# Linear attention on one core: the key-value product as four column tiles and the numerator as four row tiles, in place of two column tiles and a full-array product

**Profiler page.** The page is one execution under the profiler, slowest core; times in us unless marked ns, Lnnn a source line. Parts: engine busy times, 40 slices in busy tenths (PEclk is TensorE's granted clock), DMA queues, the critical chain, the costliest instruction groups (busy, mean ns, idle before and its releaser), DMA issues.

```text
span 515.3 us, 9108 instructions
## 1 busy us (share of the span) xinstructions
PE 506.8 (98%) x3308; PEld 440.9 (86%) x3308; DVE 432.0 (84%) x1004; ACT 228.2 (44%) x384; POOL 80.3 (16%) x65
## 2 busy tenths in 40 slices
PE   9999999999999999999999999999999999999996
PEld 5887888878889898888988889898888988889885
DVE  6877889788888888888887889888888887887996
ACT  4665435254442535435354442535435354442443
POOL 0220021101112110121101212110121101212102
PEclk9999999999999999999999999999999999999999
DMA  8402251443515335261443515235260453415102
GB/s 325 165 2 83 83 183 46 141 163 122 204 44 184 97 122 204 81 203 45 161 162 122 204 44 183 98 122 204 81 209 35 163 163 122 163 43 175 70 1 83
DMA packets 48303, 65.76 MB, mean 128 GB/s; under 512 B 2976, under 2 KB 32416, under 8 KB 48288
## 3 DMA queue, kind: packets, MB, share of 16 engines
q1 hardware_dynamic: 48144, 65.29, 36.2%
q10 hardware_dynamic: 144, 0.26, 0.1%
HBM read 35.14 MB, written 23.07 MB: 113 GB/s over the span
## 4 chain that ended last, share of the span: by engine, by line
DVE 33%; issue 32%; DMA 14%; PE 11%; POOL 6%; ACT 3%; DVEq 0%; POOLq 0%
DMA wd_raw<-x_way 9%; POOL rstd L274 6%; DMA x_way<-wu_raw 6%; DVE att L550 4%; DVE r L634 4%; DVE wg_raw L703 3%; DVE st L573 3%; DVE r L621 3%; DVE rden L536 3%; DVE h L506 3%; PE up_ps L897 3%; PE gate_ps L897 3%; PE abcd_ps L897 2%; DVE x1T_lo L499 2%; DVE wu_raw L703 2%
## 5 line engine op out<-in xcount | busy, mean ns | idle before, releaser
L335 ACT ACTIVATE silu<-gate_ps 128x512 f32<-128x512 f32 x95 | 55.2, 587 | 91.8 <-PE gate_ps L897 91.4
L330 ACT ACTIVATE h_hi<-h 128x512 fp32r<-128x512 f32 (+1 forms) x97 | 60.8, 628 | 72.5 <-DVE h L506 71.9
L506 DVE SCALAR_TENSOR_TENSOR h<-up_ps,silu 128x512 f32<-128x512 f32 x95 | 65.3, 688 | 27.4 <-ACT silu L335 26.7
L274 POOL TENSOR_TENSOR rstd<-ve,minus_half 128x4 f32<-128x4 f32 (+2 forms) x37 | 39.7, 1072 | 275.5 <-DVE ve L585 275.5
L897 PE MATMUL gate_ps<-x1T_hi,wg_hi 128*128 128x512 f32 x192 | 75.3, 392 | 0.3
L897 PE MATMUL gate_ps<-x1T_lo,wg_hi 128*128 128x512 f32 x192 | 75.1, 391 | 0.0
L897 PE MATMUL up_ps<-x1T_hi,wu_hi 128*128 128x512 f32 x192 | 75.1, 391 | 0.0
L897 PE MATMUL up_ps<-x1T_lo,wu_hi 128*128 128x512 f32 x192 | 74.8, 390 | 0.0
L499 DVE TENSOR_TENSOR h_lo<-h,h_hi 128x512 fp32r<-128x512 f32 (+1 forms) x97 | 65.1, 672 | 1.0 <-ACT h_hi L330 0.9
L290 POOL TENSOR_TENSOR xb<-x_raw,bias_sb 128x1024 f32<-128x1024 f32 x16 | 39.3, 2458 | 156.0 <-DVE den L533 138.3
L327 ACT ACTIVATE kv<-abcd_ps 128x512 f32<-128x512 f32 x55 | 32.9, 601 | 58.8 <-PE abcd_ps L897 58.8
(11 more groups left out here) (170 smaller groups left out, 1071.0 us busy)
## 6 DMA issues: line engine op xcount, KB each, us to landing
x_raw<-x_tok SPq DMA_DIRECT2D x16, 512.0 KB, 5.9
out<-out_sb SPq DMA_DIRECT2D x15, 512.0 KB, 2.6
xT_raw<-x_chan SPq DMA_DIRECT2D x14, 512.0 KB, 6.4
x_way<-wu_raw SPq DMA_DIRECT2D x28, 256.0 KB, 2.1
wd_raw<-x_way SPq DMA_DIRECT2D x28, 256.0 KB, 2.9
att_way<-wg_raw SPq DMA_DIRECT2D x28, 256.0 KB, 2.1
wkv_raw<-att_way SPq DMA_DIRECT2D x28, 256.0 KB, 3.1
x<-r SPq DMA_DIRECT2D x14, 512.0 KB, 4.5
```

The source lines that it names most:

```text
L274: nc.gpsimd.tensor_tensor(rs[:, tiles], ve[:, tiles], minus_half[:, tiles], ALU.pow).then_inc(rs_ok, 1)
L330: nc.scalar.activation(dst, src, ACT.Copy).then_inc(ok, 1)
L335: nc.scalar.activation(silu[:, j % 2, :], gate_ps[bank_of(b, j)][:], ACT.Silu, scale=WSCALE).then_inc(silu_ok[j], 1)
L506: nc.vector.scalar_tensor_tensor(out=h[:, j, :], in0=up_ps[bank_of(b, j)][:], scalar=WSCALE, in1=silu[:, j % 2, :], op0=ALU.mult, op1=ALU. ...
```

**Starting point.**

| what | value |
|---|---|
| time, median of 3 | 517.93 us (517.56 to 518.36) |
| profiled execution, its own time | 517.39 us |
| span of its trace | 515.3 us |
| PE busy | 506.8 us, 98% |
| PE weight loads busy | 440.9 us, 86% |
| VectorE busy | 432.0 us, 84% |
| ScalarE busy | 228.2 us, 44% |
| GpSimd busy | 80.3 us, 16% |
| granted TensorE clock | 0.999 of full speed |

**Computes.**

```python
def attn(x, qkv_weight, proj_weight, proj_bias):
    qkv = jax.nn.relu(jnp.einsum('bnc,oc->bno', x, qkv_weight)).reshape(B, N, 3, H, D)
    q, k, v = (qkv[:, :, 0], qkv[:, :, 1], qkv[:, :, 2])
    v_pad = jnp.concatenate([v, jnp.ones((B, N, H, 1))], axis=-1)
    vk = jnp.einsum('bnhe,bnhd->bhed', v_pad, k)
    vk_q = jnp.einsum('bhed,bnhd->bnhe', vk, q)
    y = (vk_q[..., :D] / (vk_q[..., D:] + 1e-15)).reshape(B, N, C)
    return jnp.einsum('bnc,oc->bno', y, proj_weight) + proj_bias

def ffn(x, w_gate, w_up, w_down):          # integer weights, scaled by 1/127
    h = silu(x @ wg.T) * (x @ wu.T)
    return h @ wd.T

x = layernorm(x + attn(x, ...))
x = layernorm(x + ffn(x, ...))
```

**Modification.**

- `vk_of` works on groups of 32 channels (4 heads) in place of 64: four column tiles at columns 0, 32, 64 and 96, each with 32 stationary columns and 34 moving ones (32 values and two ones). It issues twice as many matmuls.
- `vk` is stored compactly: 36 columns (32 of the numerator, 4 denominators) for each channel, its own group alone. A mask `own` for this form is built once by GpSimd at the start. The masked copy of VectorE becomes two operations over 128 partitions in place of three.
- `num_of` takes 32 channels of queries and the 36 columns of `vk` on the same 32 partitions, on a row tile of the array at rows 0, 32, 64 or 96. It issues four times as many matmuls. Row tile g writes to PSUM bank g; before, token tile t had bank t.
- The reads of the numerator and denominator on VectorE follow the new layout, with the same number of elements.

```diff
-HP = P // 2
-VW = HP + 2
-NW = P + HH
+GC = 32
+NGC = P // GC
+GH = GC // HD
+VW = GC + 2
+NW = GC + GH
...
-        kv = sb("kv", [P, NT, 4 * KC, VW])
+        kv = sb("kv", [P, NT, 2 * KC * NGC, VW])
...
-        num_ps = abcd[:, :, 0:KC * NW].rearrange("p t (k n) -> p t k n", k=KC)
+        num_ps = abcd[:, :, 0:NT * KC * NW].rearrange("p g (t k n) -> p t k g n", t=NT, k=KC)
...
             pool.wait_ge(pool_consts_ok, 1)
+            pool.wait_ge(consts_in, 16)
+            for g in range(NGC):
+                rows = slice(g * GC, (g + 1) * GC)
+                nc.gpsimd.tensor_copy(own[rows, 0:GC], hblock[rows, rows]).then_inc(own_ok, 1)
+                pool.wait_ge(own_ok, 2 * g + 1)
+                nc.gpsimd.tensor_copy(own[rows, GC:NW], hcol[rows, g * GH:(g + 1) * GH]).then_inc(own_ok, 1)
+                pool.wait_ge(own_ok, 2 * g + 2)
...
-                relu(kv[:, t, :, 0:HP], bank.rearrange("p (n c) -> p n c", c=HP), kv_ok[t])
+                relu(kv[:, t, :, 0:GC], bank.rearrange("p (n c) -> p n c", c=GC), kv_ok[t])
...
-                for half in range(2):
-                    rows = slice(half * HP, (half + 1) * HP)
-                    nc.vector.tensor_tensor(vk[rows, :, rows], vkv[rows, :, 0:HP],
-                                            hblock[rows, rows].unsqueeze(1).to_broadcast([HP, KC, HP]), ALU.mult)
-                nc.vector.tensor_tensor(vk[:, :, P:NW], vkv[:, :, HP:HP + 1].to_broadcast([P, KC, HH]),
-                                                   hcol.unsqueeze(1).to_broadcast([P, KC, HH]), ALU.mult).then_inc(vk_ok, 1)
+                nc.vector.tensor_tensor(vk[:, :, 0:GC], vkv[:, :, 0:GC],
+                                        own[:, 0:GC].unsqueeze(1).to_broadcast([P, KC, GC]), ALU.mult)
+                nc.vector.tensor_tensor(vk[:, :, GC:NW], vkv[:, :, GC:GC + 1].to_broadcast([P, KC, GH]),
+                                        own[:, GC:NW].unsqueeze(1).to_broadcast([P, KC, GH]), ALU.mult).then_inc(vk_ok, 1)
...
-                        att[:, t, :].rearrange("p (k n e) -> p k n e", k=KC, e=HD),
-                        num_ps[:, t, :, 0:P].rearrange("p k (n e) -> p k n e", e=HD),
-                        rden[:, t, :].rearrange("p (k n) -> p k n", k=KC).unsqueeze(3).to_broadcast([P, KC, HH, HD]),
-                        ALU.mult)
+                        att[:, t, :].rearrange("p (k g u e) -> p k g u e", k=KC, g=NGC, e=HD),
+                        num_ps[:, t, :, :, 0:GC].rearrange("p k g (u e) -> p k g u e", e=HD),
+                        rden[:, t, :].rearrange("p (k g u) -> p k g u", k=KC, g=NGC)
+                        .unsqueeze(4).to_broadcast([P, KC, NGC, GH, HD]), ALU.mult)
...
             def vk_of(b, bank=CC):
 
                 pe.wait_ge(kv_ok[NT - 1], b + 1)
+
                 for k in range(KC):
                     for t in range(NT):
-                        for half in range(2):
-                            n = 2 * k + half
-                            vk_mm_last = mm(bank[half * HP:(half + 1) * HP, k * VW:(k + 1) * VW],
-                                            kv[:, t, n, 0:HP], kv[:, t, 2 * KC + n, :],
-                                            start=t == 0, stop=t == NT - 1, tile_position=(0, half * HP))
+                        for g in range(NGC):
+                            n = NGC * k + g
+                            vk_mm_last = mm(bank[g * GC:(g + 1) * GC, k * VW:(k + 1) * VW],
+                                            kv[:, t, n, 0:GC], kv[:, t, KC * NGC + n, :],
+                                            start=t == 0, stop=t == NT - 1, tile_position=(0, g * GC))
                 vk_mm_last.then_inc(vk_mm, 1)
 
             def num_of(b, q=qT):
 
                 pe.wait_ge(vk_ok, b + 1)
                 pe.wait_ge(q_ok[KC - 1], b + 1)
+
                 for t in range(NT):
                     for k in range(KC):
-                        last = mm(abcd[:, t, k * NW:(k + 1) * NW], q[:, k, t * P:(t + 1) * P], vk[:, k, :],
-                                  start=True, stop=True)
+                        for g in range(NGC):
+                            rows = slice(g * GC, (g + 1) * GC)
+                            last = mm(num_ps[:, t, k, g, :], q[rows, k, t * P:(t + 1) * P], vk[rows, k, :],
+                                      start=True, stop=True, tile_position=(g * GC, 0))
                 last.then_inc(num_mm, 1)
```

More of the change, by code:

```diff
@@ L64, in build @@
         hcol = consts[:, 2 * P:]
+        own = sb("own", [P, NW])
         bias_sb = sb("bias_sb", [P, C])
@@ L132, in build @@
         squares_ok, flag_mm, flag_ok = signals("squares_ok", 3), signal("flag_mm"), signal("flag_ok")
-        ones_ok, pool_consts_ok, warm_ok = signal("ones_ok"), signal("pool_consts_ok"), signal("warm_ok")
+        ones_ok, own_ok, pool_consts_ok, warm_ok = signal("ones_ok"), signal("own_ok"), signal("pool_consts_ok"), signal("warm_ok")
         xT_in, x_in, stored = signal("xT_in"), signal("x_in"), signal("stored")
@@ L533, in att_of @@
                 nc.vector.tensor_scalar(
-                    den[:].rearrange("p t (k n) -> p t k n", k=KC), num_ps[:, :, :, P:NW], DEN_EPS, None, ALU.add).then_inc(den_ok, 1)
+                    den[:].rearrange("p t (k g u) -> p (t k) g u", k=KC, g=NGC),
+                    num_ps[:, :, :, :, GC:NW].rearrange("p t k g u -> p (t k) g u"), DEN_EPS, None, ALU.add).then_inc(den_ok, 1)
                 dve.wait_ge(den_ok, b + 1)
@@ L543, in att_of @@
                                 att[:, t, k * P:(k + 1) * P].rearrange("p (u e j) -> p j u e", j=NG, e=HD),
-                                num_ps[:, t, k, 0:P].rearrange("p (j u e) -> p j u e", j=NG, e=HD),
+                                num_ps[:, t, k, :, 0:GC].rearrange("p j (u e) -> p j u e", e=HD),
                                 rden[:, t, k * HH:(k + 1) * HH].rearrange("p (j u) -> p j u", j=NG)
@@ L667, in _ @@
             minus_hi(wkv_lo[:], wkv_raw[:], wkv_hi[:]).then_inc(wkv_lo_ok, 1)
-            nc.vector.memset(kv[:, :, :, HP:VW], 1.0)
-            for half in range(2):
-                nc.vector.memset(vk[half * HP:(half + 1) * HP, :, (1 - half) * HP:(2 - half) * HP], 0.0)
+            nc.vector.memset(kv[:, :, :, GC:VW], 1.0)
             nc.vector.memset(ones_col[:], 1.0).then_inc(ones_ok, 1)
@@ L678, in _ @@
             minus_hi(wp_lo[:], wp_raw[:], wp_hi[:]).then_inc(wp_lo_ok, 1)
-            dve.wait_ge(consts_in, 16)
             dve.wait_ge(wu_in, 16)
@@ L683, in _ @@
             minus_hi(wu_lo[:], wu_raw[:], wu_hi[:]).then_inc(ffn_lo_ok[1], 1)
+            dve.wait_ge(own_ok, 2 * NGC)
             vk_of(0, A)
```

**Effect.** The kernel needs nearly the same time, 0.48% less.

The kernel with the change takes 515.66 us (median; 514.64 to 520.03) against 518.27 us before (517.56 to 519.19): ratio 0.9952, 95% interval 0.994 to 0.9965, or 2.6 us less. The profiled execution of the change took 520.03 us with a span of 517.9 us; it lost its time in the first 130 us. There a GpSimd addition and a VectorE subtraction started together and the subtraction took 3.94 us in place of 1.76; TensorE then had only 0.24 us of work between 20 and 22 us, and its granted clock was 0.55 and 0.60 of full speed, partly at the 1.2 GHz level, in the two stretches from 24 to 26 and 26 to 28 us, where it was 1.00 in the kernel before. Only its later stretches are compared here.

The account below looks back on a forecast made before the run. TensorE was taken to bound the stretch, busy 98% of the span. Terms of -0.25, +0.3 and +0.5 gave about +0.55 us a batch, +9 us over 16 batches: 527 us, range 509 to 556.

Parts of the forecast that it names:

- The sign: Whole kernel: slower, about +0.55 us a batch, with chance 0.68 of slower by over 0.2% and 0.27 of faster.
- the keys-by-values term: `vk_of`: at an estimated 22 ns a pair it takes 1.4 + 0.2 us, 0.5 us more a batch.
- The numerator: the pace: `num_of`: a 128-column query load keeps about 104 ns; four row tiles fully overlapped give 26 ns a pair.
- the term built on it: `num_of`: 64 pairs take 1.7 us where 1.95 us stood, a gain of 0.25 us a batch.
- The change of tiling: Around `num_of`: switching to row tiles and back costs an estimated 0.3 us a batch, as around `vk_of`.
- The worry that only neighbours overlap: `num_of`: a query load then costs 52 ns, the stage 3.4 us, the time about 550 us; no separate chance given.
- Every microsecond that TensorE gains or loses counts: Stretch of `vk_of` and `num_of`: TensorE, busy 98%, bounds it, so its gains and losses count once a batch, 16 times.
- what VectorE saves in the masked copy is off the path: Masked copy before `num_of`: it ends at 402.74 us, while the first down tile covers it to 403.36; no gain.

**Why the prediction was wrong.**

**The main cause.** The change made the kernel 2.6 us faster through two things that had to come together. The four column tiles take 0.38 us a batch from TensorE, of which the row tiles give back 0.15; and the new mask tile, declared ahead of the staging buffers, moves these by 160 bytes, so that they start at a multiple of 256 bytes, and the way of x1 through memory and back gets 0.1 to 0.2 us shorter. The change with the mask tile moved behind the buffers took 517.94 us, ratio 0.9992 (0.9981 to 1.0003) to the kernel before. The kernel before with an unused tile in the mask's place took 517.51 us, ratio 0.9985 (0.9976 to 0.9994). The change has both, and 515.66 us, ratio 0.9952. The reason that they need each other: beside TensorE's loop of 30.94 us a batch runs another, 22.98 us on VectorE from the denominators to the transpose of x1 (2.76 of them waits for ScalarE and GpSimd), and then 7.8 us for x1 to go to memory and come back, rounded, up to the next denominators. That is about 30.8 us, only 0.14 us under TensorE's. A shorter TensorE alone runs into it (30.81 us a batch with the old addresses), and shorter transfers alone leave TensorE at 30.93. With the new addresses the second loop falls to about 30.55 us (30.53 measured with half of each query load left out), and the 30.71 us that the change leaves to TensorE set the pace. The 0.13 us a batch that a shorter TensorE still gains with the old addresses are lost again in the first batches, as told below.

**The sign: the keys-by-values term.** The prediction put `vk_of` at an estimated 22 ns for each pair of load and matmul, 1.6 us in place of 1.08, half a microsecond of loss a batch. It measured 8.7 ns a pair and 0.70 us, a gain of 0.38. This step alone turns the sum: -0.25 + 0.3 + 0.5 = +0.55 us a batch was forecast, and with the measured term it would have been -0.33. No row stands behind the 22 ns; they lie close to the 28 ns between the loads of the two column tiles, as if these were the price of an instruction. But the 28 ns fit what a 64-column load or a 66-column stream costs (64 x 0.8 = 52 ns, with 0.8 ns a column from loads of 64 and 128 columns that last 138 and 190 ns; 66 x 122 / 144 = 56 ns, from the numerator's 122 ns for 144 columns), shared by two tiles; with half the columns and twice the tiles, a quarter of 28, 7 ns, was the number to start from, and 8.7 came out.

The Trainium skill, "TensorE: Matmul & The Clock Gate", section "Back-to-back issue gap", gives a floor of about 25 ns for an isolated matmul of few columns; this case's trace, with 64 pairs that rotate over four column tiles, is at 8.7 ns for each pair, and the measurement decides.

**The numerator: the pace held, the sum by luck.** The prediction took a load of 128 columns to occupy its row tile for about 104 ns whatever its rows, and a quarter of that, 26 ns a pair, as the pace of four row tiles. The trace has 26.9 ns. With 64 of the 128 stationary columns it was 14.1 ns and the stage 1.07 us, and with 18 of the 36 moving columns it stayed at 26.9. But the term built on it missed: a gain of 0.25 us was forecast for the stage, 1.7 us in place of 1.95, and it measured 1.92 against 1.86, 0.06 more, since the 64 pairs take 1.72 us and the last one another 0.2 us before down's next matmul starts. The change of tiling was put at 0.3 us and measured 0.09. The two misses, 0.31 and 0.21 us, nearly cancel: the forecast had +0.05 us a batch and it measured +0.15. So row tiles for this product gain less in pace (26.9 ns x 64 against 122 ns x 16) than they lose around it. The row tiles with the two column tiles of before made the kernel 0.31% slower (ratio 1.0031, 1.0018 to 1.0044), and that kernel already had the new addresses. The worry that only neighbours overlap, and that a pair would cost 52 ns, was unfounded.

**"Every microsecond that TensorE gains or loses counts" was wrong for gains.** It rested on TensorE's 98% busy time. With the column tiles alone, at the old addresses, 0.13 of TensorE's 0.38 us showed in the steady batch and none in the time: 518.11 us, ratio 0.9998. Gate and up stretched from 10.91 to as much as 11.44 us, with waits on `h`, VectorE's product of gate and up. When half of each query load was left out, TensorE needed another 0.85 us a batch less and the batch fell by 0.19. For losses the step holds: the row tiles alone cost 0.15 us a batch on TensorE, and the batch grew by 0.15 us, from 30.94 to 31.09. A busy share does not show how far away the next limit is, nor short waits before a weight load: with the column tiles alone it reads 312.00 of 312 us between 158 and 470 us, with gate and up stretched.

**That what VectorE saves in the masked copy is off the path was right in the steady loop.** With the column tiles alone and the copy cut from about 1.11 to 0.41 us the time was still 517.76 us (ratio 0.9999), and in the whole change a copy of 0.92 us in place of 0.22 left the batch at 30.71 us; its time was 516.54 us against 515.66, too close to tell. The copy stands beside the transfer that VectorE then waits for.

**The new mask tile, `own`, was read as a mask only.** Nothing in the prediction speaks of where tiles lie. The Trainium skill, "DMA: Bandwidth & Descriptors", section "How a descriptor splits into AXI transactions", says that a transaction must start at a multiple of 256 bytes, and that a piece that starts off such a multiple is taken from the boundary below it, with bytes that are fetched for nothing. The traces agree in direction: 2.9 us against 2.8, and 3.1 against 2.9, for the two transfers back from memory, and 2.1 against 2.0 for those to it. That the mechanism is this one is not shown. The runs moved many tiles by 160 bytes at once; whether multiples of 64 or of 256 bytes matter, and for which of the tiles, was not tried.

**What stays open.** In the three batches after the first one, the kernels with column tiles lose 0.4 to 1.5 us against the kernel before: 95.75 us in place of 94.66 with the column tiles alone, 95.06 with the new addresses too, and 96.07 in the whole change with half the moving columns, whose later batches are those of the whole change. In the last of these TensorE waits for VectorE's residual sums, 1.7 us in one wait, where the longest such wait was 0.6 us before. In the whole change with the mask tile moved behind the buffers the granted clock fell as well, to 0.60 from 62 to 66 us, where it was 1.00 before. This loss is nearly as large as what the column tiles gain in ten steady batches at the old addresses, and it was not run down.

**What to carry to other kernels.**

Ask of a loop that one engine fills what its second-longest cycle is: follow VectorE and the transfers once around, and add the waits for other engines to the work; a gain on the busy engine is worth no more than the distance between the two. In the four forms measured here, a pair on small tiles of the matmul array cost what its load or its stream takes, whichever is longer, divided by the number of tiles, to within 2 ns: 28 ns (two tiles, 64 columns loaded and 66 moved), 8.7 (four, 32 and 34), 26.9 (four, 128 and 36) and 14.1 (four, 64 and 36). So column tiles paid, as the stationary side shrank with them, and row tiles that each still load 128 columns did not. Before a gain is put down to a new algorithm, give the old one the new memory layout.

**What the runs showed of the hardware that was not expected.**

- 64 pairs of load and matmul (fp32, 32 stationary and 34 moving columns, four column tiles in turn) start 8.7 ns apart at a granted clock of 1.00, the 2.4 GHz level.
- A 160-byte move of the staging tiles changes a round trip through memory: the first half of x1 is back 5.42 to 5.55 us after its transpose starts in the seven kernels with the move, and 5.59 to 5.67 us in the four without it (means of eleven rounds).
- A VectorE subtraction of 128 x 1536 elements that started beside a GpSimd addition took 3.94 us in place of 1.76. In the kernel before, the same addition started 0.7 us into the subtraction and took 3.30 us itself; the subtraction kept its 1.76, and a cast behind it took 2.42 us in place of 0.95. Each was seen in one execution:

```profile
17.50 2.39 POOL L295 TENSOR_TENSOR xb<-x_raw,bias_sb 128x1024 f32<-128x1024 f32 x1 [2.96 <-DMA bias_sb<-b_proj]
17.56 3.94 DVE L511 TENSOR_TENSOR wu_lo<-wu_raw,wu_hi 128x1536 fp32r<-128x1536 int32 x1
```

and before:

```profile
16.99 1.76 DVE L499 TENSOR_TENSOR wu_lo<-wu_raw,wu_hi 128x1536 fp32r<-128x1536 int32 x1
17.68 3.30 POOL L290 TENSOR_TENSOR xb<-x_raw,bias_sb 128x1024 f32<-128x1024 f32 x1 [16.80 <-DMA bias_sb<-b_proj]
...
19.37 2.42 DVE L495 CAST wd_hi<-wd_raw 128x1536 fp32r<-128x1536 int32 x1
```
